# Recommendation MLP on one core: on-chip row picking with the mask as the stationary operand

## What was changed

- 52 (tile, field) pairs, now called blocks, are picked on the chip: tables of fields 26, 27 and 24 for all 16 tiles, field 25 for the last 4 tiles. 396 gathers are left.
- Each table lies 98 rows to a partition, as 14 levels of 7 neighbouring rows. The one-hot mask (128 x 128 for one block and level) is the stationary operand; a level's 7 rows x 64 columns, 448 columns, stream past it, once for each of three bf16 pieces. That makes 14 x 3 matmuls of 448 columns for a block, and leaves 7 candidate rows for each sample in PSUM, with samples on partitions.
- VectorE takes the wanted one of the 7 with a product and a sum. Picked rows are then turned and multiplied like gathered ones, as pieces of their own; the two partial products of a tile are added at its end.
- VectorE makes the masks of four blocks (14 x 512) with one instruction, two sets in turn.
- The four tables are loaded and split into pieces in cuts of two levels: the first at the start, the others during the picks of the table before. Table slots alternate between two.
- Gathers land in 3 buffers rather than 2, all loops are unrolled, and turns, multiplies and ends are placed on a fixed plan of 52 x 14 steps.

The core of the diff (declarations, semaphores, loads of constants and most removed code left out; the removed code is that of the listing above):

```diff
+PICKED = (26, 27, 24, 25)
+PICKED_FROM = (0, 0, 0, 12)
...
+REACH = 98
+NEAR = 7
+LEVELS = REACH // NEAR
+WIDE = NEAR * EMB
+PARTS = 3
+UNIT = 4
+BUFFERS = 3
+STAGES = 3
+PAIR = 2
+CUTS = LEVELS // PAIR
...
+UNITS = [(k, g) for k in range(len(PICKED)) for g in range(TILES // UNIT) if g * UNIT >= PICKED_FROM[k]]
+PICKS = [(k, g * UNIT + i) for k, g in UNITS for i in range(UNIT)]
+STEPS = len(PICKS) * LEVELS
...
+LEAD = 24
+LAG = 4
+SELECT_LAG = 9
+MULTIPLY_LAG = 5
+GATHERS = sum(len(gathered_fields(t)) for t in range(TILES))
+def plan():
+    pieces = []
+    done = 0
+    for t in range(TILES):
+        for g, fields in enumerate(gather_groups(t)):
+            done += len(fields)
+            at = max(-1, (done + LAG - LEAD) * STEPS // (GATHERS - LEAD))
+            pieces.append((at, 0, t, g))
+    for t in range(TILES):
+        last = max(b for b, (_, tile) in enumerate(PICKS) if tile == t)
+        pieces.append(((last + 1) * LEVELS + SELECT_LAG, 1, t, 0))
+    pieces.sort()
+    return pieces
...
         @block.gpsimd
+            for t in range(TILES):
+                s = t % BUFFERS
+                for g, fields in enumerate(gather_groups(t)):
+                    if t >= BUFFERS:
+                        pool.wait_ge(turned, piece_of(0, t - BUFFERS, g) + 1)
+                    for f in fields:
...
                         nc.gpsimd.indirect_dma_start(
...
         @block.vector
+            def rest(m):
...
+                nc.vector.tensor_tensor(cut[:], cut[:], part[:, :, 0, :], ALU.subtract).then_inc(rest_done, 1)
+            def lowest(m):
...
+                nc.vector.tensor_tensor(part[:, :, 2, :], cut[:], part[:, :, 1, :], ALU.subtract).then_inc(low_done, 1)
+            def masks(u):
...
+                nc.vector.tensor_tensor(mask[u % 2][:], reach[:].unsqueeze(1).to_broadcast([P, LEVELS, UNIT * P]),
+                                        levels[:], ALU.is_equal).then_inc(mask_ready, 1)
+            def select(b):
+                k, t = PICKS[b]
+                dve.wait_ge(block_done, b + 1)
...
+                nc.vector.tensor_tensor(
+                    near[b % 2][:], picked_ps[b % 2][:, :WIDE].rearrange("p (n e) -> p n e", e=EMB),
+                    place_is[:, t, PICKED[k] - LOWEST, :].unsqueeze(2).to_broadcast([P, NEAR, EMB]), ALU.mult).then_inc(picked_read, 1)
+                dve.wait_ge(picked_read, b + 1)
+                nc.vector.tensor_reduce(xs[:, t, k, :], near[b % 2][:].rearrange("p n e -> p e n"), AXIS.X,
+                                        ALU.add).then_inc(selected, 1)
...
+            for j in range(CUTS):
+                rest(j)
+                if j > 0:
+                    lowest(j - 1)
+                if j == 1:
+                    masks(0)
+            lowest(CUTS - 1)
...
         @block.tensor
+            def spread_base(u):
...
+                for i in range(UNIT):
+                    mm = nc.tensor.matmul(base_ps[:, i * P:(i + 1) * P],
+                                          base[:, g * UNIT + i, PICKED[k] - LOWEST:PICKED[k] - LOWEST + 1].to_broadcast([P, P]), eye[:],
+                                          start=True, stop=True)
+            def scan(b, level):
+                k = PICKS[b][0]
+                u, i = b // UNIT, b % UNIT
+                if level == 0:
+                    if i == 0:
+                        pe.wait_ge(mask_ready, u + 1)
+                    if b >= 2:
+                        pe.wait_ge(picked_read, b - 1)
+                if b == picks_before(k) and level % PAIR == 0:
+                    pe.wait_ge(low_done, k * CUTS + level // PAIR + 1)
+                for part in range(PARTS):
+                    mm = nc.tensor.matmul(picked_ps[b % 2][:, :WIDE], mask[u % 2][:, level, i * P:(i + 1) * P],
+                                          table[k % 2][:, level, part, :],
+                                          start=(level == 0 and part == 0),
+                                          stop=(level == LEVELS - 1 and part == PARTS - 1))
...
+            for step in range(-1, LAST_STEP + 1):
+                while multiplies < len(PIECES) and MULTIPLY_AT[multiplies] <= step:
+                    multiply(multiplies)
...
+                while turns < len(PIECES) and TURN_AT[turns] <= step:
...
+                    turn(turns)
...
+                if 0 <= step < STEPS:
+                    b, level = step // LEVELS, step % LEVELS
+                    if level == 4 and b % UNIT == 0 and b // UNIT + 1 < len(UNITS):
+                        spread_base(b // UNIT + 1)
+                    scan(b, level)
```

More of the change, by code:

```diff
@@ L29 @@
 P = 128
-SLOTS = 2
[L31 to L43, removed]
+EMB = 64
+DMA_INC = 16
+TILES = 16
+FIELDS = 28
+CHUNKS = FIELDS // 2
+PICKED = (26, 27, 24, 25)
+PICKED_FROM = (0, 0, 0, 12)
+LOWEST = min(PICKED)
+WHOLE = 1.5 * 2.0 ** 23
+REACH = 98
+NEAR = 7
+LEVELS = REACH // NEAR
+WIDE = NEAR * EMB
@@ new lines, with scanned, gathered_fields @@
+PARTS = 3
[4 more added lines that the diff above has]
+CUTS = LEVELS // PAIR
+SPREAD = 112
+SLOTS = 2
+FIRST_SCANNED = 0
+SCANNED = 1
+BLOCKS = [(0, 0)]
+UNITS = [(k, g) for k in range(len(PICKED)) for g in range(TILES // UNIT) if g * UNIT >= PICKED_FROM[k]]
+PICKS = [(k, g * UNIT + i) for k, g in UNITS for i in range(UNIT)]
+STEPS = len(PICKS) * LEVELS
+def scanned(t):
+    return [k for k in range(len(PICKED)) if t >= PICKED_FROM[k]]
+def gathered_fields(t):
+    return [f for f in range(FIELDS) if f not in [PICKED[k] for k in scanned(t)]]
@@ new lines, in gather_groups @@
+def gather_groups(t):
+    fields = gathered_fields(t)
+    return [fields[i:i + 8] for i in range(0, len(fields), 8)]
+LEAD = 24
[16 more added lines that the diff above has]
+    return pieces
@@ new lines, with piece_of, last_piece, slots @@
+PIECES = plan()
+TURN_AT = [at for at, _, _, _ in PIECES]
+MULTIPLY_AT = [at + MULTIPLY_LAG for at in TURN_AT]
+LAST_STEP = max(STEPS, max(MULTIPLY_AT) + 1)
+def piece_of(kind, t, g):
+    return next(n for n, p in enumerate(PIECES) if p[1:] == (kind, t, g))
+def last_piece(kind, t):
+    return piece_of(kind, t, len(gather_groups(t)) - 1 if kind == 0 else 0)
+def slots(kind, t, g):
+    fields = len(scanned(t)) if kind == 1 else len(gather_groups(t)[g])
+    return fields // 2, fields % 2 == 1
@@ L46, in rec_mlp @@
+FIRST = [0 if last_piece(0, t) < last_piece(1, t) else 1 for t in range(TILES)]
+KEPT = sorted(range(TILES), key=lambda t: last_piece(FIRST[t], t))
+ENDED = sorted(range(TILES), key=lambda t: last_piece(1 - FIRST[t], t))
 def rec_mlp(nc, user_ids, item_ids, sparse_ids, user_emb, item_emb, sparse_tables, W1, b1, W2, b2,
[L47 removed]
+            scan_ids, ident, scan_numbers, out):
     B = user_ids.shape[0]
[L49 removed]
+    sparse_fields = sparse_ids.shape[1]
@@ L52, in rec_mlp @@
     features, hidden = W1.shape
[L53 to L72, removed]
-    sparse_rows = sparse_tables.rearrange("f v e -> (f v) e")
[L75 to L94, removed]
+    assert B == TILES * P and sparse_fields + 2 == FIELDS and emb == EMB and hidden == P
+    assert features == FIELDS * EMB and item_emb.shape == user_emb.shape
+    assert REACH * (P - 1) < sparse_vocab <= REACH * P and LEVELS * NEAR == REACH and CUTS * PAIR == LEVELS
+    sparse_rows = sparse_tables.rearrange("f v e -> (f v) e")
+    kinds = len(PICKED)
     with ExitStack() as ctx:
@@ L104, in sem @@
             return ctx.enter_context(nc.semaphore(name))
[L106 to L113, removed]
+        pair_ids = sb("pair_ids", [P, 2, TILES], I32)
+        field_ids = sb("field_ids", [P, TILES, sparse_fields], I32)
+        wrap = sb("wrap", [P, TILES, FIELDS])
+        rows = sb("rows", [P, TILES, FIELDS], U32)
+        place = sb("place", [P, TILES, kinds])
+        base = sb("base", [P, TILES, kinds])
+        place_is = sb("place_is", [P, TILES, kinds, NEAR])
+        numbers = sb("numbers", [P, REACH + 1])
+        levels = sb("levels", [P, LEVELS, UNIT * P], BF16)
         warm = sb("warm", [1, 1])
-        w1 = sb("w1", [P, chunks, hidden])
-        w1_scan = sb("w1_scan", [P, SCANNED, hidden])
+        w1 = sb("w1", [P, CHUNKS, hidden])
+        w1_odd = sb("w1_odd", [EMB, hidden])
         b1_row = sb("b1_row", [1, hidden])
@@ L142, in rec_mlp @@
[L142 to L145, removed]
+        x = [sb(f"x{s}", [P, FIELDS * EMB]) for s in range(BUFFERS)]
+        xs = sb("xs", [P, TILES, kinds, EMB])
+        xt = [sb(f"xt{k}", [P, 4 * P]) for k in range(2)]
+        stage = [sb(f"stage{k}", [P, PAIR, WIDE]) for k in range(STAGES)]
+        table = [sb(f"table{k}", [P, LEVELS, PARTS, WIDE], BF16) for k in range(2)]
@@ new lines, in rec_mlp @@
+        reach = sb("reach", [P, UNIT * P], BF16)
+        mask = [sb(f"mask{k}", [P, LEVELS, UNIT * P], BF16) for k in range(2)]
+        near = [sb(f"near{k}", [P, NEAR, EMB]) for k in range(2)]
+        kept = sb("kept", [P, TILES, hidden])
+        total = sb("total", [P, hidden])
+        weighed = sb("weighed", [P, hidden])
```

(266 more changed lines are left out.)

261 lines of the change are left out of this document (62 added, 199 removed).

## The computation

```python
ue = user_emb[user_ids]                       # 125000 x 64
ie = item_emb[item_ids]                       # 125000 x 64
se = jax.vmap(lambda t, idx: t[idx], in_axes=(0, 1), out_axes=1)(sparse_tables, sparse_features)
se = se.reshape(se.shape[0], -1)              # 26 tables of 12500 x 64
concat = jnp.concatenate([ue, ie, se], axis=-1)
h = jax.nn.relu(concat @ W1 + b1)             # W1 1792 x 128
raw = h @ W2 + b2                             # W2 128 x 1
y = jax.nn.sigmoid(raw)
```

## Baseline

| | |
|---|---|
| time, median of 3 runs (lowest to highest) | 550.68 us (550.67 to 551.11) |
| span of the profiled execution, first to last instruction | 548.5 us, 10904 instructions |
| mean granted TensorE clock over the span (1 is full) | 0.882 |
| busy: TensorE / VectorE / ScalarE / GpSimd | 385.4 / 288.2 / 76.7 / 406.1 us |
| chain that ended last | GpSimd 72%, issue 25%, everything else 3% |
| indirect DMAs | 430 |

### Profiler output for the unedited kernel

One profiled execution on the slowest core, in us unless ns is written; L12 is line 12 of the kernel. 1 busy time (PEld: TensorE's weight loads), 2 busy tenths in 40 slices (PEclk: granted clock), 3 DMA queues, 4 the chain that ended last, 5 costly groups with the idle time before them and its releaser, 6 DMA issues.

```text
span 548.5 us, 10904 instructions
## 1 busy us (share of the span) xinstructions
PE 385.4 (70%) x3146; PEld 316.5 (58%) x3146; DVE 288.2 (53%) x803; ACT 76.7 (14%) x192; POOL 406.1 (74%) x434
## 2 busy tenths in 40 slices
PE   0342331898699799797979979699796979952443
PEld 0231320696667668586767857578585866842232
DVE  6558887786286457463673635646365563600000
ACT  2245554000010001000010100101001000100000
POOL 5777777777777777777777777777777777777773
PEclk9999999999799999797997979989797897975555
DMA  7445554333333333233323333333233333333331
GB/s 170 72 73 121 119 120 73 29 27 27 28 28 28 27 26 28 26 26 26 26 26 26 27 26 27 26 26 26 25 27 28 25 28 27 28 26 26 28 26 16
DMA packets 20141, 22.25 MB, mean 41 GB/s; under 512 B 8310, under 2 KB 10743, under 8 KB 20123
## 3 DMA queue, kind: packets, MB, share of 16 engines
q0 software_dynamic: 13760, 14.12, 31.0%
q1 hardware_dynamic: 5322, 7.40, 4.6%
q10 hardware_dynamic: 1042, 0.48, 0.4%
HBM read 21.96 MB, written 0.01 MB: 40 GB/s over the span
## 4 chain that ended last, share of the span: by engine, by line
POOL 72%; issue 25%; DMA 1%; PE 1%; POOLq 1%; ACT 0%; DVE 0%; ACTq 0%; DVEq 0%
POOL x L216 72%; DMA x<-L_rec_sparse_tables_dram,rows 1%; DMA field_ids<-n_r_sparse_features_dram 1%; PE h_ps L431 1%; PE xt_ps L417 0%; POOLq L96 0%; POOLq L225 0%; ACT xt L357 0%; PE h_ps L435 0%; POOLq L213 0%; POOLq L214 0%; ACTq L330 0%; ACT y L402 0%; DVE weighed L245 0%; ACT xt L356 0%
## 5 line engine op out<-in xcount | busy, mean ns | idle before, releaser
L216 POOL DMA_INDIRECT x<-L_rec_sparse_tables_dram,rows x398 | 375.6, 944 | 121.3 <-issue 121.3
L276 DVE TENSOR_SCALAR mask<-reach_of_ps,numbers 125x384 bf16<-125x384 bf16 x600 | 203.2, 410 | 157.9 <-PE picked_ps L446 156.5
L446 PE MATMUL picked_ps<-mask,high_mid 125*128 125x256 bf16 (+1 forms) x1200 | 214.2, 261 | 4.6 <-issue 1.0
L446 PE MATMUL picked_ps<-mask,low 125*128 125x256 bf16 (+1 forms) x1200 | 209.6, 258 | 0.0
L417 PE MATMUL xt_ps<-eye,x 128*128 128x128 f32 x212 | 46.6, 344 | 114.4 <-DMA x<-L_rec_sparse_tables_dram,rows 114.3
L446 PEld LDWEIGHTS picked_ps<-mask,high_mid 125*128 125x128 bf16 (+1 forms) x1200 | 104.9, 103 | 32.3 <-issue 17.9
L446 PEld LDWEIGHTS picked_ps<-mask,low 125*128 125x128 bf16 (+1 forms) x1200 | 102.5, 103 | 11.6
L417 PEld LDWEIGHTS xt_ps<-eye,x 128*128 128x128 f32 x212 | 30.1, 172 | 125.0 <-DMA x<-L_rec_sparse_tables_dram,rows 123.2
L431 PE MATMUL h_ps<-w,xt 128*128 128x128 f32 x424 | 76.0, 326 | 31.4 <-ACT xt L357 30.3
L357 ACT COPY xt<-xt_ps 128x512 f32<-128x512 f32 (+1 forms) x68 | 33.3, 490 | 393.9 <-PE xt_ps L417 393.0
L431 PEld LDWEIGHTS h_ps<-w,xt 128*128 128x128 f32 x424 | 63.7, 226 | 39.5 <-ACT xt L357 36.5
(11 more groups left out here) (41 smaller groups left out, 70.0 us busy)
## 6 DMA issues: line engine op xcount, KB each, us to landing
x<-L_rec_sparse_tables_dram,rows POOLq DMA_INDIRECT x398, 3.3
loaded_rows<-L_rec_sparse_tables_dram SPq DMA_DIRECT2D x20, 280.0 KB
w<-in_L_rec_W_dram SPq DMA_DIRECT2D x1, 896.0 KB
loaded_rows<-L_rec_sparse_tables_dram SPq DMA_DIRECT2D x20, 32.5 KB
x<-in_L_rec_user_emb_dram,rows POOLq DMA_INDIRECT x16
x<-in_L_rec_item_emb_dram,rows POOLq DMA_INDIRECT x16
field_ids<-n_r_sparse_features_dram ACTq DMA_DIRECT2D x1, 208.0 KB, 3.0
w_scan<-in_L_rec_W_dram ACTq DMA_DIRECT2D x4, 32.0 KB
```

Source lines behind the costliest of these rows:

```text
L216: nc.gpsimd.indirect_dma_start(out=x[s][:, f * emb:(f + 1) * emb], out_offset=None, in_=table, in_offset=bass.IndirectOffsetOnAxis(ap=rows ...
L276: nc.vector.tensor_scalar(mask[k][:], reach_ps, numbers[:holders, bass.ds(j * MASKS + k, 1)], None, ALU.is_equal).then_inc(mask_ready, 1)
L446: mm = nc.tensor.matmul(picked_ps[:, at:at + size], part[:, bass.ds(j * MASKS + (a * REACH + k), 1), :].rearrange("p r e -> p (r e)"), mas ...
```

## A guess before measuring

The prediction took TensorE to become the bound: picks about 413 us, turns and multiplies 84, spreading about 17, together 514 us; with picks as if begun at 25 us and 7 us of tail, span 541, time 543 us (522 to 572).

## Timing with the edit

The edit cost 4.1% of the run time.

The kernel became slower: 573.42 us (573.07 to 574.33, 4 runs) against 550.67 us, a ratio of 1.0413 with a 95% interval of 1.0398 to 1.0427.

A forecast was written before the change was run, and what follows sets the result against it.

The forecast's parts named there:

- The gathers, 396 at 1.25 us, end near 500 us; buffers hold them back.: GpSimd's gather stream: 396 gathers left, ending near 500 us after a start at 8 us, held back by buffers.
- TensorE becomes the bound.: TensorE's whole work: picks, turns, multiplies and spreading sum to 514 us, some 5 us of it before the first pick.
- The forecast span: Whole kernel on TensorE: first block as if picks began at 25 us, 7 us of tail, 541 us in all.
- The steady rate: TensorE's picking matmuls at full clock: 0.43 ns a column, 420 us for 978,000 columns, about 413 us with longer matmuls.
- its terms: TensorE's work: picks about 413 us, 236 chunks of turn and multiply 84 us, spreading of bases and bias about 17 us.
- The first block ends as if picks had begun at 25 us, since the masks and table pieces are not ready earlier.: Kernel start: first mask set takes 7.6 us, seven table cuts some 13 us more, so picks effectively begin at 25 us.
- TensorE stays at full clock, since it waits for no gathers.: TensorE throughout the kernel: no waits for gathers, so full clock and picks of about 413 us.
- The strongest way named for the other side: TensorE's clock stays at 0.91, picks take 454 rather than 413 us, time about 584 us; slower had chance 0.32.
- Faster, with a chance of 0.60.: Whole kernel's time against the kernel before: 543 us; chances faster 0.60, same 0.08, slower 0.32.

## Review

### Why the prediction was wrong

The prediction was 543 us, faster; the time was 573.42 us, slower. **The main cause of the measured outcome is that TensorE's work, 520 us now, and its late start together take longer than the whole kernel took before, and that, at the same time and to nearly the same length, the new VectorE instructions hold the gathers up.** Either alone makes the kernel slower than before. With one input of the mask instruction moved to PSUM, so that the masks held no gather, the kernel took 566.07 us, with TensorE full; with a third of the picking matmuls left out instead (the picked rows are then less exact), 573.13 us, with TensorE waiting 127.2 us for gathers; with both, 528.71 us, which is 4.0% faster than before.

- *The gathers, 396 at 1.25 us, end near 500 us; buffers hold them back.* This step failed: it put the cost of VectorE's new instructions to the gathers at nothing. The gathers' number was right, their pace was not: GpSimd was busy for 437.0 us instead of the 374 us that 396 times 944 ns make, and the last gather came at 560 us. In this trace a gather that starts while VectorE runs a mask or a subtraction, both with two inputs in SBUF, ends some 0.82 us after that instruction: 4.28 us instead of 0.94 under a mask instruction of 3.89 us, 1.79 us under a subtraction of 1.09 us. The 13 masks cost the gathers 43 us in this way, and the subtractions that split the tables 19 us. Buffers held GpSimd back for 0.3 us in all. With one input of the mask instruction moved to PSUM, it ran for 7.62 us and not one gather was held by it, and GpSimd's busy time fell by 41.6 us. The kernel before made its masks from one tensor, in PSUM, and split its tables with one input in PSUM; the longest gather in its trace took 1.08 us, so the price of two inputs in SBUF could not be read there. The Trainium skill, "SBUF — State Buffer", section "Who interferes with whom", says that a VectorE instruction with two SBUF inputs contends with a GpSimd instruction that reads SBUF (a gather takes its row numbers from there), and the page's section "Summary: rules for kernel authors" that the second of the two to issue is blocked until the first is done. The trace agrees where the gather comes second, with the 0.82 us above. It does not agree the other way round: a subtraction that began during a gather took its usual 1.09 us.
- *TensorE becomes the bound.* Right in kind, as the run with the masks' input in PSUM shows (TensorE is 92% of its chain). The forecast span was 25 us to the first pick, 509 us of work and 7 us of tail, 541 us. Measured: 36.0 us, 519.9 us (566.0 - 36.0 less 10.1 us of waits), 10.1 us of waits for gathers, and 6.5 us of tail: 572.5 us. The steady rate was right: 33 matmuls of 448 columns follow each other in 6.24 us, 189 ns each, or 413 us for all 2184. The work came out 11 us longer than its terms: counted from start to start on the timeline, the runs of picks took 419 us, and the turns, multiplies and the rest 101 us instead of 96.
- *The first block ends as if picks had begun at 25 us, since the masks and table pieces are not ready earlier.* Mis-sized by 11 us. What was late was not the masks (the first took 3.89 us, not the 7.6 us forecast) but gathers: the plan turns 16 gathered fields ahead of the first pick, and TensorE takes its work in order, so it sat 17.2 us before the second group. Most of this is the hold-up again: with the masks' input in PSUM the first pick began at 27.0 us. With the turns also moved behind the first picks it began at 24.7 us, and the kernel took 563.13 us instead of 566.07, a gain of 2.9 us only; TensorE then waited 7.1 us for the pieces of the first table.
- *TensorE stays at full clock, since it waits for no gathers.* The clock was right (1.00, at the upper level); the waits were not nothing, but 10.1 us after the first pick. The strongest way named for the other side, a clock of 0.91 that would give 584 us, did not come about: the time went over for a reason that the prediction did not name.
- *Faster, with a chance of 0.60.* By its own sum the forecast had 8 us in hand under the time before (550.68 - 543), on a TensorE that was to be full from its first pick to the end. Every hole in such an engine adds to the time in full, and the holes and terms that it had too small came to 32 us (11 of start, 11 of work, 10 of waits); a chance of 0.60 was too high for that margin.

### What to carry to other kernels

Before work is moved off a bounding engine, set the price on both sides: a pick taken off GpSimd saved 1.25 us there and cost TensorE 42 x 189 ns = 7.9 us, and TensorE's busy time grew by 141 us (526.7 - 385.4) in a kernel that had left it 163 us idle (548.5 - 385.4). The 22 us between them are less than TensorE's late start alone. When two streams end together, take each away alone and both at once, since the parts (7.4 and 0.3 us here) tell nothing of the whole (44.7 us). And when gathers issued by GpSimd set the time, look at where the inputs of every VectorE instruction lie: here one operand in PSUM doubled the length of an instruction, from 3.89 to 7.62 us, and still gave 41.6 us of GpSimd's time back.

### What the runs showed of the hardware

- In these traces a VectorE instruction of two SBUF inputs holds up a GpSimd gather that starts during it, whether VectorE runs fast (7168 bf16 elements in 3.89 us) or not (896 float32 elements in 1.09 us); the gather ends some 0.82 us behind either. A gather that started before it is not slowed: the one of 178.70 us took 0.94 us though a subtraction began at 178.97. With one of the inputs in PSUM none is held: not the 78 gathers that start during the masks of 7.62 us, nor the 21 that start during the selecting products of 0.62 us in the changed kernel. The move of the masks' input to PSUM also changed its type (bf16 to float32) and the instruction's pace, but the float32 subtractions with two SBUF inputs hold gathers too, so the type is not what decides.
- TensorE's mean granted clock was 1.00 in the changed kernel, where TensorE waited 35.2 us for gathers, and 0.988 with the masks' input in PSUM, where it waited 16.1 us for them and 11.8 us for a copy. It was 0.906 with a third of the picking left out, where it waited 127.2 us for gathers, 0.935 with both edits (81.3 us), and 0.882 in the kernel before (114.3 us for gathers and 30.3 us for copies). The clock was high where TensorE was full; no run changed the waits alone.
